# An attentional factorization machine on eight cores: the softmax of the second group in pieces with running maxima, and turns and copies moved

## The chip, the cores and the metric

The kernel runs on the 8 cores of one Trainium2 chip. Each core takes one eighth of the batch, with its own copy of the tables and weights, and no core talks to another. The metric is the device time of the slowest core, in microseconds (us); lower is better.

## The reference, cut to what matters

```python
linear_part = jnp.sum(lin_table[x], axis=1)               # x: 4096 samples, 40 fields each
embd = V_table[x]                                         # 4096 x 40 x 64
pw = embd[:, :, None, :] * embd[:, None, :, :]            # every pair of fields
h = jax.nn.relu(jnp.einsum('bijk,ka->bija', pw, W1) + b1)
scores = jnp.einsum('bija,ao->bijo', h, W2) + b2          # a 40 x 40 table of scores per sample
probs = jax.nn.softmax(scores, axis=2)                    # over each row of the table
weighted_embd = jnp.sum(jnp.sum(probs * pw, axis=2), axis=1)
return jax.nn.sigmoid(linear_part + weighted_embd @ Wf + bf)[:, 0]
```

The scores are symmetric in i and j, so a kernel can compute the 820 pairs with j at most i and mirror them. With Wf pulled inside, a row's result is the sum over j of exp(score - max) times a weighted dot product of two embeddings, divided by the sum of the exponentials.

## The kernel before, in words

A core has 512 samples: 2 **groups** of 256, and in a group 2 halves of 128 samples (one sample per partition once scores are tables). All is float32.

**Gathers.** GpSimd (POOL) issues 160 indirect DMAs (L403), 80 per group, number r of a group bringing one field of one half into `raw`. At most 2 are in flight (FLIGHT): number n waits for the landing of n - 2. A small memset (`filled`, L401) stands ahead of most of them; in the second group, behind the gathers named in SQUARES_AT, a copy of scores stands there instead.

**Units.** The pairs are worked off in 205 **units** of 8 pairs. Of a unit, VectorE (DVE) multiplies embeddings into a ring `prod` of 6 units (L652), TensorE (PE) applies W1 (`hidden`, L463), ScalarE (ACT) applies bias and relu (L622, one instruction per unit), and PE multiplies by W2 (`scores`, L476). The product of unit u waits until `hidden(u - 6)` is done, so DVE runs at most 6 units ahead of PE. Units 0 to 102 are of the first group, the others of the second, whose last 32 units (173 on, the **rectangle**) hold the pairs of fields 0 to 31 with fields 32 to 39.

**Batches.** Scores gather in a PSUM bank over a batch of units (BLOCKS). At a batch's end ACT copies the bank to `stage` (L583), PE turns it (L433), and ACT empties the turned bank into `seq`, a list of pairs (L547 and L540; the last batch straight into the tables, L522). POOL then copies each run of pairs into the symmetric table `square` as a row and as a column (`square_run`, L367 and L368) and, for the rectangle, as blocks (`square_rectangle`, L377 and L378).

**Turns by unit number.** EVENTS places PE's turns ahead of `hidden(u)` of a given unit: `fields` (gathered rows turned into `et`, L429, emptied by ACT at L515), `block` (a batch), `part` (6 per group: dot products of embeddings, L450, fed by ACT's `scaled` at L576 and copied to `gram` by ACT, two copies each, L564) and `gram` (10 per group: L438, copied to `dot` by ACT, L553 and L555). Parts and gram turns share PSUM banks 6 and 7, so a turn waits until the one before it in its bank is emptied.

**Softmax.** PARTS cuts the tables into 8 sets of whole rows. Each goes through max (L676), below (subtract the maximum, L678), the exponential on ACT (L589), sum (L681), dots (L683) and dot sum (L686). Each step is written into DVE's one instruction stream behind the product of a given unit; those at unit NU (205) stand behind the last product. A max waits on the semaphore `squared` for `squares_until(n)`, the number of squares that batch n and those ahead of it give:

```python
if what == "max":
    dve.wait_ge(squared, squares_until(part.n))
```

DVE, like each engine, works through its instructions in their written order, so what stands behind a waiting step waits too. For the first group n is 3: the batch that ends at unit 128 holds the group's last pairs and also the first runs of the second group, and `squares_until(3)` counts both: 40 runs of the first group and 19 of the second, 59 in all. The first 37 squares are written between gathers, and the others behind the last gather, in the order of the runs:

```python
for run in SQUARES[len(SQUARES_AT):]:
    square_run(run)
```

Of the kernel before, what the change touches and what calls it, by code (L numbers as in the profile page):

```python
# [35 lines left out]
BLOCKS = (32, 32, 32, 32, 32, 24, 10, 6, 5)  # L36
# [10 lines left out]
FIELDS_AT = ((0, 2, 8, 18, 32, 46, 50, 55, 63, 78), (90, 98, 100, 106, 111, 120, 130, 140, 151, 158))  # L47
# [5 lines left out]
SQUARES_AT = tuple(range(8, 27)) + tuple(range(44, 62))  # L53
# [16 lines left out]
def attentional_fm(nc, x_idx, lin_first, lin_last, W1, b1, W2, b2, Wf, bf, sorting, out):  # L70
# [8 lines left out]
    LASTQ = UNIT * sum(BLOCKS[:-1])  # L79
# [33 lines left out]
    assert F - EARLY == UNIT and BASE[NB - 4] < RECT < BASE[NB - 3]  # L113

    with ExitStack() as ctx:
# [23 lines left out]
        seq = sb("seq", [P, HALVES, LEAD + LASTQ + GAP])  # L139
# [7 lines left out]
        mx = sb("mx", [P, G, HALVES, F])  # L147
        num = sb("num", [P, G, HALVES, F])
        den = sb("den", [P, G, HALVES, F])
# [21 lines left out]
        direct = sem("direct")  # L171
# [21 lines left out]
        y_ready = sem("y_ready")  # L193
        stored = sem("stored")
# [53 lines left out]

        def samples_of(g, s):
# [39 lines left out]
        class Part:  # L289
            def __init__(self, g, rows, n, first, exp, sums, dots):  # L290
                self.g, self.rows, self.n = g, rows, n
                self.first, self.exp, self.sums, self.dots = first, exp, sums, dots


        R5, R6, R7 = (BASE[n] - RECT for n in range(NB - 3, NB))
# [8 lines left out]
        STEPS = []  # L304
        for number, part in enumerate(PARTS):
            STEPS += [(part.first, number, "max"), (part.first + 1, number, "below"), (part.sums, number, "sum"),
                      (part.dots, number, "dots"), (part.dots + 1, number, "dot sum")]
        STEPS = [s for s in sorted(STEPS, key=lambda s: s[0]) if s[0] < NU] + [
            (NU, n, what) for n in (5, 6, 7) for what in ("max", "below", "sum", "dots", "dot sum")
            if n > 5 or what not in ("max", "below")]  # L310
        ORDER_SOFT = [(number, what) for _, number, what in STEPS]
        ORDER_EXP = sorted(range(len(PARTS)), key=lambda n: (PARTS[n].exp, n))
        assert len(set(ORDER_SOFT)) == len(ORDER_SOFT) == 5 * len(PARTS)

        def soft_at(number, what):
            return ORDER_SOFT.index((number, what)) + 1

        def last_rows(h, up):

            units = range(BASE[NB - 1] + up, NU, 2)  # L320
            src = ps[:, SCORE_BANKS[(NB - 1) % 2], :].rearrange("p (r h u x t) -> p h u t x r", r=FPC, h=HALVES, u=2, x=2)
            return slice(units[0] - RECT, units[-1] - RECT + 1, 2), src[:, h, up, 0:len(units)]
# [8 lines left out]
        def squares_until(n):  # L331

            rectangles = sum(BASE[m + 1] > RECT for m in range(n + 1) if m < NB - 1)
            return len([r for r in SQUARES if last_unit(r) < BASE[n + 1]]) + rectangles

        @block.sync
        def _(sp):


            sp.dma_start(idx[0:CELL, 0, :], x_idx[0, 0:CELL, :]).then_inc(idx_loaded[0], 16)  # L340
            sp.dma_start(idx[0:CELL, 1, :], x_idx[0, CELL:P, :]).then_inc(idx_loaded[1], 16)
            sp.dma_start(idx[CELL:P, 1, 0:FH - HALVES], x_idx[0, CELL:P, HALVES:FH]).then_inc(idx_loaded[1], 16)
# [16 lines left out]
        def _(pool):  # L359
# [10 lines left out]
            def square_rectangle(n):  # L370

                first, end = max(RECT, BASE[n]), BASE[n + 1]
                pool.wait_ge(emptied, done("block", n))
                rows = slice(first - RECT, end - RECT)
                for h in range(HALVES):
                    pairs = seq[:, h, seq_at(UNIT * first):seq_at(UNIT * end)].rearrange("p (i j) -> p i j", j=UNIT)
                    nc.gpsimd.tensor_copy(square[:, 1, h, rows, EARLY:F], pairs)  # L377
                    ins = nc.gpsimd.tensor_copy(square[:, 1, h, EARLY:F, rows].rearrange("p j i -> p i j"), pairs)  # L378
                ins.then_inc(squared, 1)

            fill = 0
            for g in range(G):
                for r in range(FH):
                    number = FH * g + r
                    if r == 0:
                        pool.wait_ge(idx_loaded[2 * g], 16 if g else 32)
                    if g == 0 and r == FH // 2:
                        pool.wait_ge(idx_loaded[1], 32)
# [120 lines left out]
        def _(act):  # L509
            def empty(use):  # L510
# [5 lines left out]
                elif use[0] == "block" and use[1] == NB - 1:  # L516

                    for h in range(HALVES):
                        for up in range(2):
                            rows, src = last_rows(h, up)  # L520
                            to = square[:, 1, h, rows, EARLY:F].rearrange("p t (x r) -> p t x r", r=FPC)
                            ins = nc.scalar.activation(to, src, ACT.Identity, bias=b2_col[:, 0:1])  # L522
                    ins.then_inc(emptied, 1)
                elif use[0] == "block":
                    n = use[1]
                    src = ps[:, bank, :].rearrange("p (r h v t) -> p h t v r", r=FPC, h=HALVES, v=4)
                    for stream, (g, width) in enumerate(STREAMS):
# [8 lines left out]
                        if g:  # L536
                            at = LEAD + GAP + UNIT * (BASE[n] + 2 * first)
                            for h in range(HALVES):
# [5 lines left out]
                        for h in range(HALVES):  # L544
# [4 lines left out]
                    ins.then_inc(emptied, 1)  # L549
# [6 lines left out]
                else:  # L556
# [5 lines left out]
                    for s in range(2):  # L562
                        at = F * (P // 2 * s + b)
                        ins = nc.scalar.copy(gram[0:GP, at:at + F * rows], ps[0:GP, TURN_BANKS[s], 0:F * rows])  # L564
                    ins.then_inc(emptied, 1)
# [19 lines left out]
            def exponential(number):  # L585
                part = PARTS[number]
                act.wait_ge(soft, soft_at(number, "below"))
                for a, b in part.rows:
                    ins = nc.scalar.activation(square[:, part.g, :, a:b, :], square[:, part.g, :, a:b, :], ACT.Exp)  # L589
                ins.then_inc(exp_done, 1)  # L590

            def before(u):
                for n in range(NB):
                    if stage_at(n) == u:
                        take_scores(n)
                for g in range(G):
                    for n in range(len(GRAM_PARTS)):
                        if PARTS_AT[g][n] - 1 == u:
                            scale(g, n)
                if u == NU:  # L600
                    exponential(len(PARTS) - 2)
                for use in events_at(u):
                    empty(use)
                if u == NU:
                    exponential(len(PARTS) - 1)
                for number in ORDER_EXP:
                    if PARTS[number].exp == u < NU:
                        exponential(number)

            act.dma_start(idx[CELL:P, 0, 0:FH - HALVES], x_idx[0, 0:CELL, HALVES:FH]).then_inc(idx_loaded[0], 16)  # L610
# [14 lines left out]
            act.wait_ge(last, 8)  # L625
# [3 lines left out]
        def _(dve):  # L629
# [27 lines left out]
            def softmax_step(number, what):  # L657
                part = PARTS[number]
                g = part.g
                if what == "max":  # L660
                    dve.wait_ge(squared, squares_until(part.n))
                    if part.n == NB - 1:
                        dve.wait_ge(direct, 1)
                elif what == "below":
                    dve.wait_ge(soft, soft_at(number, "max"))
                elif what == "sum":
                    dve.wait_ge(exp_done, ORDER_EXP.index(number) + 1)
                elif what == "dots":
                    dve.wait_ge(emptied, done("gram", g, NET - 1))
                    dve.wait_ge(soft, soft_at(number, "sum"))  # L670
# [117 lines left out]
```

## Time and profile before

| | us |
|---|---|
| median of 3 runs (lowest, highest) | 456.83 (444.68, 459.18) |
| profiled execution, its own time | 446.88 |
| its span on the slowest core (core 0) | 445.2 |
| spans of cores 0 to 7 | 445.2, 441.2, 443.3, 438.4, 437.2, 437.9, 435.5, 438.3 |
| busy on core 0: PE / ACT / DVE / POOL | 372.3 / 295.4 / 292.3 / 247.6 |

The span runs from the first to the last instruction of one core; the time of an execution is 1.7 us above the slowest span. Busy time is a sum over an engine's instructions. In the rows, `x` is a count, the number in brackets is the time that the engine sat idle ahead of the instruction, and the name behind `<-` is what ended that idle time. PEclk is the granted TensorE clock as a share of 2.4 GHz.

### The profile page before, as it was taken

How to read it: one execution, taken by the hardware profiler on the slowest of the kernel's cores; microseconds unless marked ns; L12 is line 12 of the kernel's file. 1: busy time of each engine (PE TensorE's matmuls, PEld its weight loads, DVE VectorE, ACT ScalarE, POOL GpSimd, SP SyncE). 2: the span in 40 equal slices, each digit the busy share in tenths (PEclk: the TensorE clock that was granted, in tenths of full speed). 3: DMA queues.
4: the chain of work that ended last, by engine and by line, in shares of the span. 5: the costliest groups of instructions: out<-in, count | busy, mean ns of one | idle time of the engine just before them, and what ended most of it. 6: DMA issues, size and time to landing. Idle time of an engine off the chain costs nothing.

```text
span 445.2 us, 10803 instructions; the slowest of 8 cores (435.5 to 445.2 us)
## 1 busy us (share of the span) xinstructions
PE 372.3 (84%) x3685; PEld 118.4 (27%) x3685; DVE 292.3 (66%) x395; ACT 295.4 (66%) x367; POOL 247.6 (56%) x448
## 2 busy tenths in 40 slices
PE   0239789899999899999968998969998999999930
PEld 0111222222222122222212212245434553322210
DVE  0315849497798578777763875812648687559975
ACT  1025467777778677787654784756799978888641
POOL 4776767767777677767698998775005000030310
PEclk9999899999999899999996998988999899999995
DMA  2111011111111111111001001110000000000000
GB/s 31 24 19 23 16 19 24 19 19 22 20 21 19 25 18 21 21 18 17 14 16 19 14 13 19 18 23 5 1 2 1 3 4 2 1 1 0 1 1 0
DMA packets 6715, 6.23 MB, mean 14 GB/s; under 512 B 3972, under 2 KB 4104, under 8 KB 6664
## 3 DMA queue, kind: packets, MB, share of 16 engines
q0 software_dynamic: 5120, 5.34, 7.8%
q8 instruction: 31, 0.51, 0.5%
q1 hardware_dynamic: 1464, 0.21, 0.3%
q14 instruction: 20, 0.16, 0.1%
q10 hardware_dynamic: 80, 0.02, 0.0%
HBM read 5.55 MB, written 0.00 MB: 12 GB/s over the span
## 4 chain that ended last, share of the span: by engine, by line
POOL 31%; PE 26%; issue 21%; DMA 12%; DVE 5%; ACT 3%; POOLq 1%; DVEq 0%; ACTq 0%
POOL raw L403 21%; PE ps L463 11%; DMA raw<-lin_first,idx 7%; POOL filled L401 6%; PE ps L450 6%; PE ps L476 5%; DMA raw<-lin_last,idx 4%; POOL square L367 2%; PE ps L438 2%; POOL square L368 2%; DVE prod L652 1%; ACT gram L564 1%; ACT scaled L576 1%; DMA idx<-x_idx 1%; DVE square L678 1%
## 5 line engine op out<-in xcount | busy, mean ns | idle before, releaser
L622 ACT ACTIVATE hid<-ps,b_col 128x1024 f32<-128x1024 f32 x205 | 221.8, 1115 | 81.0 <-PE ps L463 69.2
L463 PE MATMUL ps<-prod,w 64*64 64x512 f32 x1640 | 218.9, 635 | 14.9 <-DVE prod L652 7.5
L652 DVE TENSOR_TENSOR prod<-et 128x1024 f32<-128x1024 f32 (+7 forms) x137 | 126.5, 960 | 62.5 <-PE ps L463 59.7
L652 DVE TENSOR_TENSOR prod<-et,ps 128x1024 f32<-128x1024 f32 (+14 forms) x177 | 123.8, 767 | 37.2 <-ACT et L515 21.1
L476 PE MATMUL ps<-hid,w_slot 128*32 128x512 f32 x820 | 111.4, 612 | 0.1
L403 POOL DMA_INDIRECT raw<-lin_first,idx x80 | 81.7, 1021 | 28.9 <-issue 22.3
L403 POOL DMA_INDIRECT raw<-lin_last,idx x80 | 80.0, 1000 | 24.7 <-issue 21.8
L463 PEld LDWEIGHTS ps<-prod,w 64*64 64x64 f32 x1640 | 53.6, 137 | 130.9 <-issue 127.2
L367 POOL COPY square<-seq 128x2 f32<-128x2 f32 (+34 forms) x77 | 26.4, 343 | 84.0 <-ACT seq L540 83.8
L401 POOL MEMSET filled<- 128x256 f32 x115 | 36.7, 319 | 20.6 <-DMA raw<-lin_first,idx 7.8
L429 PE MATMUL ps<-ident,raw 128*128 128x128 f32 x80 | 15.0, 318 | 32.8 <-DMA raw<-lin_last,idx 31.0
L476 PEld LDWEIGHTS ps<-hid,w_slot 128*32 128x32 f32 x820 | 16.5, 108 | 86.9 <-issue 86.8
L450 PE MATMUL ps<-scaled,et 64*40 64x40 f32 x1024 | 28.0, 280 | 7.8 <-ACT et L515 2.3
L515 ACT COPY et<-ps 128x512 f32<-128x512 f32 x20 | 11.7, 586 | 34.3 <-PE ps L429 19.3
L450 PEld LDWEIGHTS ps<-scaled,et 64*40 64x40 f32 x1024 | 26.2, 195 | 18.5 <-issue 18.4
L368 POOL COPY square<-seq 128x2 f32<-128x2 f32 (+19 forms) x80 | 26.2, 329 | 0.0
L429 PEld LDWEIGHTS ps<-ident,raw 128*128 128x128 f32 x80 | 9.8, 159 | 50.4 <-issue 50.4
L564 ACT COPY gram<-ps 104x480 f32<-104x480 f32 (+1 forms) x24 | 11.1, 515 | 11.8 <-PE ps L450 9.5
L681 DVE TENSOR_REDUCE den<-square 128x20 f32<-128x800 f32 (+3 forms) x8 | 7.9, 987 | 15.1 <-ACT square L589 15.1
L377 POOL COPY square<-seq 128x88 f32<-128x88 f32 (+2 forms) x6 | 5.2, 860 | 18.9 <-ACT seq L540 18.9
L576 ACT ACTIVATE scaled<-et,wf_col 128x480 f32<-128x480 f32 (+1 forms) x24 | 14.5, 658 | 0.0
L438 PEld LDWEIGHTS ps<-ident,gram 104*128 104x128 f32 x80 | 10.4, 201 | 14.9 <-issue 14.9
(45 smaller groups left out, 109.6 us busy)
## 6 DMA issues: line engine op xcount, KB each, us to landing
raw<-lin_first,idx POOLq DMA_INDIRECT x80
raw<-lin_last,idx POOLq DMA_INDIRECT x80
ident<-sorting SPq DMA_DIRECT2D x1, 64.0 KB, 2.1
idx<-x_idx SPq DMA_DIRECT2D x2, 20.0 KB, 3.0
idx<-x_idx SPq DMA_DIRECT2D x1, 40.0 KB, 2.9
w<-W SPq DMA_DIRECT2D x2, 16.0 KB
b_col<-b SPq DMA_DIRECT2D x2, 0.2 KB
w_col<-W SPq DMA_DIRECT2D x2, 0.2 KB
```

Source lines behind the costliest of these rows:

```text
L367: nc.gpsimd.tensor_copy(square[:, g, :, a:f, f], seq[:, :, at:at + n - 1])
L368: nc.gpsimd.tensor_copy(square[:, g, :, f, a:f + 1], seq[:, :, at:at + n]).then_inc(squared, 1)
L401: nc.gpsimd.memset(filled[:], 0.0).then_inc(fills, 1)
L403: nc.gpsimd.indirect_dma_start(out=raw[:, r // HALVES, ROW * (r % HALVES):ROW * (r % HALVES + 1)], out_offset=None, in_=(lin_first, lin_la ...
L429: mm = nc.tensor.transpose(ps[:, bank, P * j:P * (j + 1)], raw[:, FPC * i + j, 1:1 + HALVES * K], ident[:])
L438: mm = nc.tensor.transpose(ps[:, bank, P * j:P * j + GP], gram[0:GP, FPC * i + j:P * F:F], ident[0:GP, 0:GP])
L450: mm = nc.tensor.matmul(ps[at:at + F, TURN_BANKS[s], F * r:F * (r + 1)], samples_of(g, s)[half, :, b + r], scaled[half, n % 2, s, :, r], s ...
L463: mm = nc.tensor.matmul(ps[K * xy:K * (xy + 1), 2 * (u % 2) + h, :], w1[half, :], prod[half, u % RING, BANK * xy:BANK * (xy + 1)], start=T ...
L476: mm = nc.tensor.matmul(ps[32 * c:32 * c + 32, SCORE_BANKS[n % 2], :], w2_slot[:, 32 * t:32 * t + 32], hid[:, u % HRING, BANK * h:BANK * ( ...
L576: nc.scalar.activation(scaled[:, n % 2, s, :, 0:rows], samples_of(g, s)[:, :, b:b + rows], ACT.Identity, scale=wf_col[:, 0:1]).then_inc(sc ...
L622: nc.scalar.activation(hid[:, u % HRING, :], z, ACT.Relu, bias=b1_col[:, 0:1]).then_inc(hid_ready, 1)
L652: ins = nc.vector.tensor_tensor(ring[:, at:at + wide * n].rearrange("p (n c) -> p n c", c=wide), et[:, g, first + wide * a:first + wide * ...
```

## The change

1. **Batches**: BLOCKS ends batches at units 160, 173, 192, 200 and 205 where it had 160, 184, 194, 200 and 205, so that the second group's triangles are complete with batch 5.
2. **Pieces**: the second group's table is cut into 9 pieces by rows and columns (PIECES 4 to 12; the arguments are slot, rows, columns, batch, source, and the units of max and below, of the exponential, of sum, dots and dot sum). Three come from `square`; six, in the rectangle, are read by DVE straight from `seq`, so POOL's rectangle copies and the copy L703 go. Each piece has its own maximum and sums in one of 4 slots; two mergers bring slots to a common maximum (a max over slots, a subtraction, an exponential on ACT, two products, two sums and a copy).
3. **The first group's softmax** starts behind the product of unit 148, where it started behind that of unit 160; its dots start behind unit 169 (were 172), and its division stands behind unit 180 (stood behind the last product).
4. **Second group's steps**: 17 of them stand behind products of units 184 to 200, the others behind the last product (BEHIND).
5. **Turns of fields** of the second group move from units 90, 98, 100, 106, 111, 120, 130, 140, 151, 158 to 98, 101, 104, 109, 116, 125, 137, 149, 158, 163.
6. **Copies**: of the two copies of a part to `gram`, DVE takes one, behind the product 4 units later (COPY_LEAD); PE's next turn waits for both.
7. **Emptying a batch** of units up to 102 is split: ACT does one half of the samples ahead of unit u, the other ahead of u + 1.
8. **Squares**: 3 more are written between gathers (behind gathers 65, 66 and 67), so 40 are; the last batch is emptied into `seq` by two instructions.
9. **First index loads**: two DMAs on SP's queue, 128 partitions each, in place of three on SP's and one on ACT's; three memsets on DVE at the start fill the unused slots.

```diff
-BLOCKS = (32, 32, 32, 32, 32, 24, 10, 6, 5)
+BLOCKS = (32, 32, 32, 32, 32, 13, 19, 8, 5)
-FIELDS_AT = (..., (90, 98, 100, 106, 111, 120, 130, 140, 151, 158))
+FIELDS_AT = (..., (98, 101, 104, 109, 116, 125, 137, 149, 158, 163))
+COPY_LEAD = 4
-SQUARES_AT = tuple(range(8, 27)) + tuple(range(44, 62))
+SQUARES_AT = tuple(range(8, 27)) + tuple(range(44, 62)) + tuple(range(65, 68))
...
-        PARTS = [Part(0, ((0, 10),), 3, 160, 161, 164, 172),
-                 Part(0, ((10, 20),), 3, 162, 163, 166, 174),
-                 Part(0, ((20, 30),), 3, 164, 165, 168, 176),
-                 Part(0, ((30, 40),), 3, 166, 167, 170, 178),
-                 Part(1, ((0, R5),), 5, 192, 194, 198, 200),
-                 Part(1, ((R5, R6),), 6, 203, 202, NU, NU),
-                 Part(1, ((R6, R7),), 7, NU, NU, NU, NU),
-                 Part(1, ((R7, F),), 8, NU, NU, NU, NU)]
+        PIECES = [Piece(0, (0, 10), ALL, 3, "table", 148, 149, 152, 169, 170),
+                  Piece(0, (10, 20), ALL, 3, "table", 150, 151, 154, 171, 172),
+                  Piece(0, (20, 30), ALL, 3, "table", 152, 153, 156, 173, 174),
+                  Piece(0, (30, 40), ALL, 3, "table", 154, 155, 158, 175, 176),
+                  Piece(1, (0, 16), (0, EARLY), 5, "table", 184, 183, 189, 193, NU),
+                  Piece(1, (16, EARLY), (0, EARLY), 5, "table", 186, 185, 191, 195, NU),
+                  Piece(1, LATE, LATE, 5, "table", 188, 187, 192, 197, 197),
+                  Piece(2, (0, R6), LATE, 6, "rows", 200, 198, NU, NU, NU),
+                  Piece(2, LATE, (0, R6), 6, "columns", 200, 198, NU, NU, NU),
+                  Piece(2, (R6, R7), LATE, 7, "rows", NU, NU, NU, NU, NU),
+                  Piece(3, LATE, (R6, R7), 7, "columns", NU, NU, NU, NU, NU),
+                  Piece(2, (R7, EARLY), LATE, 8, "rows", NU, NU, NU, NU, NU),
+                  Piece(2, LATE, (R7, EARLY), 8, "columns", NU, NU, NU, NU, NU)]
+        BEFORE_NU += [(180, ("divide", 0, 0, F))]
+        BEHIND = [(4, "dot sum"), (9, "max"), (10, "max"), (9, "below"), (10, "below"), (5, "dot sum"),
+                  (7, "sum"), (8, "sum"), (7, "dots"), (8, "dots"), (7, "dot sum"), (8, "dot sum"),
+                  (9, "sum"), (10, "sum"), (9, "dots"), (10, "dots"), (9, "dot sum"), (10, "dot sum"),
+                  ("merge", 0, "top"), ("merge", 0, "low"), ("merge", 0, "scale"), ("merge", 0, "add"),
+                  (11, "max"), (12, "max"), (11, "below"), (12, "below"),
+                  ("merge", 1, "top"), ("merge", 1, "low"), ("divide", 1, 0, R7),
+                  (11, "sum"), (12, "sum"), (11, "dots"), (12, "dots"), (11, "dot sum"), (12, "dot sum"),
+                  ("merge", 1, "scale"), ("merge", 1, "add"), ("divide", 1, R7, F)]
+        MERGERS = (((0, F), (1, 4)), ((R7, F), (1, 3)))
...
-            for n in range(NB - 4, NB - 1):
-                square_rectangle(n)
...
             def turn(use):
                 if freed(use):
                     pe.wait_ge(emptied, freed(use))
+                if copied_before(use):
+                    pe.wait_ge(gram_copied, copied_before(use))
...
                     _, g, i = use
                     pe.wait_ge(emptied, done("part", g, len(GRAM_PARTS) - 1))
+                    pe.wait_ge(gram_copied, len(GRAM_PARTS) * (g + 1))
...
+                nc.scalar.copy(gram[0:GP, F * b:F * (b + rows)], ps[0:GP, TURN_BANKS[0], 0:F * rows]).then_inc(emptied, 1)
...
+            def copy_part(g, n):
+                b, rows = GRAM_PARTS[n]
+                dve.wait_ge(turned, done("part", g, n))
...
+                at = F * (P // 2 + b)
+                nc.vector.tensor_copy(gram[0:GP, at:at + F * rows], ps[0:GP, TURN_BANKS[1], 0:F * rows]).then_inc(gram_copied, 1)
...
+            def piece_step(number, what):
...
                 if what == "max":
+                    if piece.source == "table":
+                        dve.wait_ge(squared, squares_until(piece.n))
+                    else:
+                        dve.wait_ge(emptied, done("block", piece.n))
...
                 product(number)
+                for at, use in EVENTS:
+                    if use[0] == "part" and cell + width * n == CELLS * (at + COPY_LEAD + 1):
+                        copy_part(use[1], use[2])
+                while taken < len(BEFORE_NU) and CELLS * (BEFORE_NU[taken][0] + 1) <= cell + width * n:
+                    softmax_step(BEFORE_NU[taken][1])
+                    taken += 1
```

## Rows read from the trace of the kernel before

**Rows 1.** The page's chain that ended last, shares of the span by engine.

```profile
POOL 31%; PE 26%; issue 21%; DMA 12%; DVE 5%; ACT 3%; POOLq 1%; DVEq 0%; ACTq 0%
```

**Rows 2.** ACT's relus (L622): window, length, busy (xcount), PEclk, DMA share, GB/s.

```profile
0.00:289.30 289.30, 159.65 (x149) 0.97 0.13 20
289.30:318.10 28.80, 6.93 (x6) 0.88 0.06 12
318.10:344.20 26.10, 11.15 (x10) 1.00 0.01 2
344.20:366.00 21.80, 7.07 (x6) 0.93 0.01 3
366.00:387.60 21.60, 11.15 (x10) 1.00 0.01 2
387.60:424.80 37.20, 24.73 (x23) 1.00 0.00 1
```

**Rows 3.** PE in order of time: start us, duration us, what; turns of fields.

```profile
235.34 1.08 PE L429 MATMUL ps<-ident,raw 128*128 128x128 f32 x4 [5.14 <-DMA raw<-lin_last,idx]
...
272.34 1.09 PE L429 MATMUL ps<-ident,raw 128*128 128x128 f32 x4 [2.15 <-DMA raw<-lin_last,idx]
```

**Rows 4.** POOL in order of time, second group's gathers and squares.

```profile
232.62 0.97 POOL L403 DMA_INDIRECT raw<-lin_last,idx  x1 [0.16 <-issue]
...
237.60 0.97 POOL L403 DMA_INDIRECT raw<-lin_first,idx  x1 [0.36 <-issue]
...
269.46 1.06 POOL L403 DMA_INDIRECT raw<-lin_last,idx  x1 [0.16 <-issue]
...
298.69 0.95 POOL L403 DMA_INDIRECT raw<-lin_last,idx  x1 [0.27 <-ACT et L515]
...
303.43 1.20 POOL L368 COPY square<-seq 128x22 f32<-128x22 f32 x1
...
306.78 0.21 POOL L368 COPY square<-seq 128x38 f32<-128x38 f32 x1
```

**Rows 5.** POOL's L368 behind the last gather: busy us with count.

```profile
299.60:307.20 7.60, 5.37 (x22) 0.78 0.05 10
```

**Rows 6.** POOL on core 2, its last square of batch 3.

```profile
308.26 0.21 POOL L368 COPY square<-seq 128x38 f32<-128x38 f32 x1
```

**Rows 7.** DVE and ACT in order of time, the first group's softmax.

```profile
316.98 0.98 DVE L676 TENSOR_REDUCE mx<-square 128x20 f32<-128x800 f32 x1
...
331.59 0.87 ACT L589 ACTIVATE square<-square 128x800 f32<-128x800 f32 x1
```

**Rows 8.** PE and ACT around parts of the first group.

```profile
301.14 2.02 PE L463 MATMUL ps<-prod,w 64*64 64x512 f32 x8
...
306.35 1.10 PE L463 MATMUL ps<-prod,w 64*64 64x512 f32 x8
...
306.70 1.02 ACT L564 COPY gram<-ps 104x480 f32<-104x480 f32 x2 [1.09 <-PE ps L450]
...
307.97 2.47 PE L450 MATMUL ps<-scaled,et 64*40 64x40 f32 x94 [0.53 <-ACT gram L564]
```

**Rows 9.** PE and ACT in the last units.

```profile
400.48 1.95 PE L463 MATMUL ps<-prod,w 64*64 64x512 f32 x16
...
403.35 1.95 PE L463 MATMUL ps<-prod,w 64*64 64x512 f32 x16
...
421.55 0.87 ACT L589 ACTIVATE square<-square 128x800 f32<-128x800 f32 x1 [2.10 <-DVE square L678]
```

**Rows 10.** DVE from the last product to the end.

```profile
419.34 1.22 DVE L652 TENSOR_TENSOR prod<-et 128x1024 f32<-128x1024 f32 x1
...
439.06 1.24 DVE L686 TENSOR_REDUCE num<-square 128x26 f32<-128x1040 f32 x1
...
440.82 0.19 DVE L746 TENSOR_TENSOR num<-num,den 128x26 f32<-128x26 f32 x1
441.11 0.32 DVE L748 TENSOR_REDUCE inter<-num 128x4 f32<-128x160 f32 x1
```

More of the change, by code:

```diff
@@ L247, in field_block, with copied_before @@
             return f // FPC if stream == 2 else NET // 2 * stream + f // (2 * FPC)
+        def copied_before(use):
+            return max([len(GRAM_PARTS) * b[1] + b[2] + 1 for b in banks_before(use) if b[0] == "part"], default=0)
         def samples_of(g, s):
@@ L304, in attentional_fm @@
[L304 to L322, printed above, removed]
+        class Piece:
+            def __init__(self, slot, rows, columns, n, source, first, exp, sums, dots, dot_sums):
+                self.slot, self.g, self.rows, self.columns, self.n, self.source = slot, min(slot, 1), rows, columns, n, source
+                self.first, self.exp, self.sums, self.dots, self.dot_sums = first, exp, sums, dots, dot_sums
@@ new lines, in attentional_fm @@
+        BEFORE_NU = []
+        for number, piece in enumerate(PIECES):
+            BEFORE_NU += [(piece.first, (number, "max")), (piece.first, (number, "below")), (piece.sums, (number, "sum")),
+                          (piece.dots, (number, "dots")), (piece.dot_sums, (number, "dot sum"))]
+        BEFORE_NU += [(180, ("divide", 0, 0, F))]
+        BEFORE_NU = [e for e in sorted(BEFORE_NU, key=lambda e: e[0]) if e[0] < NU]
+        BEHIND = [(4, "dot sum"), (9, "max"), (10, "max"), (9, "below"), (10, "below"), (5, "dot sum"),
[6 more added lines that the diff above has]
+                  ("merge", 1, "scale"), ("merge", 1, "add"), ("divide", 1, R7, F)]
@@ new lines, in attentional_fm, with soft_at @@
+        ORDER_SOFT = [key for _, key in BEFORE_NU] + BEHIND
+        MERGERS = (((0, F), (1, 4)), ((R7, F), (1, 3)))
+        ORDER_EXP = sorted([n for n in range(len(PIECES)) if PIECES[n].exp < NU], key=lambda n: (PIECES[n].exp, n)) + [
+            9, 10, ("merge", 0), 11, 12, ("merge", 1)]
+        assert len(ORDER_SOFT) == len(set(ORDER_SOFT)) == 5 * len(PIECES) + 4 * len(MERGERS) + 3
+        assert len(ORDER_EXP) == len(PIECES) + len(MERGERS)
+        def soft_at(*key):
+            return ORDER_SOFT.index(key) + 1
@@ L324, in attentional_fm, with raised @@
+        def raised(what):
+            return ORDER_EXP.index(what) + 1
         SQUARES = [r for r in RUNS if r[4] < UNIT * RECT]
@@ L368, in square_run @@
                 nc.gpsimd.tensor_copy(square[:, g, :, f, a:f + 1], seq[:, :, at:at + n]).then_inc(squared, 1)
[L370 to L379, printed above, removed]
             fill = 0
@@ L509, in _, with halves_apart, empty @@
         def _(act):
-            def empty(use):
+            def halves_apart(use):
+                return use[0] == "block" and CELLS * BASE[use[1]] < STARTS[2]
+            def empty(use, halves=range(HALVES)):
                 act.wait_ge(turned, done(*use))
@@ L583, in take_scores, with exponential @@
                 nc.scalar.copy(stage[:], ps[:, SCORE_BANKS[n % 2], :]).then_inc(scores_staged, 1)
[L585 to L590, printed above, removed]
+            def exponential(what):
+                if what in range(len(PIECES)):
+                    piece = PIECES[what]
+                    act.wait_ge(soft, soft_at(what, "below"))
+                    table = square[:, piece.g, :, slice(*piece.rows), slice(*piece.columns)]
+                else:
+                    rows, slots = MERGERS[what[1]]
+                    act.wait_ge(soft, soft_at("merge", what[1], "low"))
+                    table = low[:, slice(*slots), :, slice(*rows)]
+                nc.scalar.activation(table, table, ACT.Exp).then_inc(exp_done, 1)
             def before(u):
+                if u == NU:
+                    exponential(9)
+                    exponential(10)
                 for n in range(NB):
@@ L670, in softmax_step @@
                     dve.wait_ge(soft, soft_at(number, "sum"))
+                    ins = nc.vector.tensor_tensor(table, table, dot[:, g, a:b, :, c:d].rearrange("p i h j -> p h i j"), ALU.mult)
                 else:
                     dve.wait_ge(soft, soft_at(number, "dots"))
[L673 to L686 removed]
```

195 lines of the change are left out of this document (103 added, 92 removed).

## The prediction, made blind

> **What bounds the kernel now.** I read the chain of waits first. POOL holds 31% of it and DMA 12% [rows 1]: the front is bound by gathers. Counting ACT's relus, one per unit, shows where: unit 149 starts at 289.4, and only 56 units and the turns follow [rows 2]. PE's turns of fields waited 5.14 us for a gather at unit 120 and 2.15 us at unit 140 [rows 3]. From there PE bounds: two units take 2.87 us, 1.435 each [rows 9]; six units with parts take 28.8 us; six with the second group's parts 21.8 us; the ten with gram turns behind each set 26.1 and 21.6 us; the last 23 units 37.2 us [rows 2]. The end is DVE's: from the last product, over at 420.56, to the sum `inter` at 441.11 are 20.55 us, and 4.1 us follow to the span's end [rows 10].
>
> The row that decides lies on POOL behind its gathers, where it looks free. Its last gather starts at 298.69 [rows 4]. Only then come the 22 remaining squares of batch 3 [rows 5], the last over at 306.99 [rows 4], on core 2 at 308.47 [rows 6]. These are the 59 squares that the first max waits for. Before, that max stands behind product 160 and starts at 316.98 [rows 7], 10 us later: the wait costs nothing. In the changed kernel it stands behind product 148. Unit 149 starts at 289.4 even now, and DVE is ahead of PE.
>
> **Part by part, up to the release.** Moved turns of fields: in front of unit 149 they can return at most the two waits of 5.14 and 2.15 us and the slow stretch behind them. Split emptying of batches: shorter ACT bursts, PE waits less. New index loads and the ACT DMA that goes: between -0.5 and +0.5 us at the start, taken as 0; so are three short memsets on DVE, which waits for weights then. All this brings DVE to the max sooner, where it only waits longer: 0 us. What counts is when POOL has written square 59; call it T0.
>
> POOL still has 160 gathers. Of gather 63's start at 269.46, 16 gathers took 29.2 us to gather 79's at 298.69; with DVE standing still, the three from 232.62 to 237.60 took 1.66 each with a square in each [rows 4]. DVE will stand still here: 16 x 1.66 = 26.6 us, the last one at 296.1, its issue over at 297. Squares 38 to 40 now replace memsets between gathers. The other 19 took some 6 us, 1 us of it in one copy of 1.20 us where its neighbours of about that size take 0.2 [rows 4]; now 5 us: T0 = 302. Against it, the gathers up to number 63 have squares between them and DVE beside them, and DVE's standstill at unit 120 goes; each blocked copy costs 1 us, so up to +3. Bounds for T0 are 302 and 308; I take 305, and 306.5 on the latest core (core 2 is now 1.5 later than core 0).
>
> By the Trainium skill, page "SBUF — State Buffer", section "Who interferes with whom", a VectorE instruction with two SBUF inputs holds off a GpSimd instruction that reads SBUF for its whole length, and one with a single input does not. The 1.20 us copy agrees; by the rule alone, with DVE idle, T0 would be 302.
>
> **From T0 to unit 156.** PE has done unit 148 and stands still, since product 149 stands behind max and below of piece 0. DVE restarts with no lead and finds the first group's softmax between its products. Prices: a step over 800 elements 0.98, exponential 0.87 [rows 7], product 1.22 [rows 10], a gram copy half of 1.02, part 2.47, `hidden` 1.10 at 2.4 GHz and 2.02 at the 1.2 GHz that was granted after idling [rows 8], 0.1 to a dependent start. After T0: max, below 2.2; product 149 3.4; 150 4.5; max, below 6.6; 151 and 152 8.9; sum, max, below 11.9; 153 and 154 14.3; only here stands DVE's copy of part 0, over at 14.8. PE did part 0 long ago, but part 1 needs that copy: 14.9 to 17.4. ACT empties it and does exponential 1 (18.9), DVE's sum waits for that, then max, below, product 155, copy 1 at 23.6. Part 2 to 26.2, `hidden(152)`, part 3 to 29.6, exponential 2 to 31.1, sum, product 157, copy 3 at 33.7; part 4 to 36.3, `hidden`, part 5 to 38.2, exponential 3 to 39.5, sum, product 159, copy 5 at 42.0, which the gram turn of unit 156 waits for; unit 156's relu at 43.8. So moving one copy to DVE, meant as 0.5 us less on ACT, here puts PE in step with DVE. I take 44.
>
> **From unit 156 on.** 156 to 165: nine tenths of the 26.1 us [rows 2], 23.5; one turn of fields more (0.6), four exponentials fewer on ACT (4 x 0.87, of which I give PE less than half): 22.5. 165 to 171: 21.8 before; PE waited 0.53 for the two gram copies [rows 8], now side by side: 20.5. DVE's first-group dots (8 x 0.98) fit, as its product and copy need 1.7 of 3.6 us. 171 to 181: 21.6, plus 0.8 for batch 5's turn at unit 177: 22.4. 181 to 204: 37.2 before, less that turn and the wait behind the exponential (ACT sat idle 2.10 [rows 9]): 35. DVE's work from product 184 on is 21 x 1.2 = 25.2 us plus 13.4 for the moved steps (8 over 1024 elements at 1.23, 5 over 128 at 0.3, 4 over 304 at 0.48), 38.6, against PE's 40.8 from unit 178 (3 units with a gram turn at 2.1, 23 at 1.435, two batch turns): barely covered. Max 4 waits for 11 squares of batch 5, about 3 us of POOL from unit 177; DVE gets there at unit 178 to 179: covered within 1 us, and without it every product from 185 on is late. POOL's rectangle copies and L703 gone: off the path. Sum to the last relu: T0 + 144.4.
>
> **The end.** Before, the last product ended 4.2 ahead of 424.8, where the last relu starts; I take 3, as PE waits less. Steps cost 0.16 plus 1.04 ns per element, from 1.24 at 1040 and 0.19 at 26 [rows 10]. Behind the last product stand 46 instructions: the left-over linear sums, dot sums of 4 and 5, pieces 7 to 10: 7.9; merger 0 with its trip to ACT: 3.4; pieces 11 and 12, merger 1, two divisions: 5.0. Together 16.3 where 20.55 stood: 4.2 less, though the last batch's own table is 160 elements and not 1040. The last batch's emptying (two instructions, not four) is ready while merger 0 runs. Then 4.1.
>
> By the Trainium skill, page "VectorE: DVE Perf Modes", section "The TRN2 errata — SBUF-src ops pay a fixed extra latency per instruction", the fixed part is about 150 cycles at 0.96 GHz, paid by each of many small tiles. The two rows give the same 0.16 us. It speaks against the mergers: an estimate by the page is 7.2 us for the 46 without any overlap, and the end would be about 1.5 us longer than my sum.
>
> **The sum.** T0 305 + 144.4 - 3 + 16.3 + 4.1 = 466.8; the latest core's T0 adds 1.5: span 468.3, time 470.0, against 446.88 profiled: 23 us slower. The median of the three runs of before is 456.83, 10 above the profiled execution; the later two fifths run as before, the standstill does not scale, so I add 2: **472**.
>
> **Rivals.** (a) **Copies don't put PE in step**, since DVE wins a lead back before part 1: unit 156 at T0 + 35, so 461. For it: PE and ACT are half idle there; against it: DVE's written order leaves copy 0 behind product 154. Chance 0.15. (b) **DVE is late at the end too**: products 185 to 204 and the steps between don't fit under PE (margin 2.2 us), and the granted clock stays at 1.2 GHz through the parts, `hidden` 0.9 us longer each [rows 8]: +10, so 480. For it: ACT waited 2.10 for DVE there even now [rows 9]. Chance 0.13. (c) **No change**: POOL is early and PE alone bounds. T0 303.5 + 3.4 + 56 x 1.435 (80.4) + 12 parts (1024 matmuls at 2.47 / 94: 26.9) + 20 gram turns at 0.7 (21.6 / 10 less 1.435: 14) + 3.6 for six other turns (half of the slow 1.08 and a little [rows 3]) + 17.4 for the end = 449.2, time 451: nothing here can be skipped, so it is a floor unless T0 falls. Chance 0.06. (d) **Faster**, with one place and one price: the max at product 148 doesn't wait. Then the two gather waits with their slow stretches (10), fields 8 out of the parts (3), gram copies (2), the wait at unit 202 (2) and the end (3 to 4) come in: 427. It decides at square 59: it must be written by about 270, when product 148 ends in that case; the rows have it at 307, with 16 gathers to come. Chance 0.03. The main forecast has 0.63.
>
> **Numbers.** 2% is about what a measurement of this kernel tells from no change. Slower by over 2%: 0.63 + 0.15 + 0.13, less 0.01: 0.90. Within 2%: 0.07. Faster: 0.03. The range takes T0's 302 to 308, case (a) below and part of (b) above: 458 to 485.
>
> **What would show it.** In the changed trace: DVE's first max idle some 30 us with POOL's L368 as releaser; PE idle as long, its clock at half there; 149 relus before T0 and the 150th about 4 us behind it; PE's L450 waiting for DVE's copies; unit 156 near T0 + 44; fields' turns at units 125 and 149 with under 2 us of wait; the stretch from last product to `inter` near 16 us. Wrong would be: no wait at the first max, or gathers that end well before 290.

## The result, and the profile after

The changed kernel takes 473.72 us (median of 4 runs, 472.75 to 478.61), the kernel before 450.75 us beside it (443.57 to 459.18). The ratio is 1.070 (95% interval 1.066 to 1.075): slower by 7%. Executions with one die disturbed are left out of the ratios. The profiled execution has spans of 467.3 to 471.3 us; core 3 is the slowest, and the rows of after are from it.

The busy shares of the changed kernel in 40 slices of 11.8 us (a digit is tenths; PEclk is the granted TensorE clock):

```profile
PE   0438989899999999999899920056789999999880
...
DVE  0334867795987788488784700195365568599985
ACT  1125757777778677977668740053469977897761
POOL 4777777667777777786998987700000300300000
PEclk9999999999999999999989975576789999999995
```

PE, DVE and ACT stop in slice 24 and stand until slice 26 while POOL goes on, and the granted clock falls to half. DVE in order of time shows what it stood for, and POOL what ended it (start us, duration us, then idle time and releaser in brackets):

```profile
265.90 2.44 DVE L678 TENSOR_TENSOR prod<-et 128x1024 f32<-128x1024 f32 x2
304.54 0.99 DVE L710 TENSOR_REDUCE mx<-square 128x20 f32<-128x800 f32 x1 [36.19 <-POOL square L400]
305.63 0.99 DVE L713 TENSOR_TENSOR square<-square,mx 128x800 f32<-128x800 f32 x1
```

```profile
271.84 0.95 POOL L424 DMA_INDIRECT raw<-lin_last,idx  x1 [0.37 <-issue]
...
298.37 0.95 POOL L424 DMA_INDIRECT raw<-lin_last,idx  x1 [0.37 <-issue]
...
304.23 0.20 POOL L400 COPY square<-seq 128x38 f32<-128x38 f32 x1
```

Ahead of the first max, behind product 148, DVE sat idle 36.19 us for the square of 38 elements that ends batch 3, the same copy that ended at 306.99 before [rows 4] and held up nothing. The relus by stretch answer to [rows 2]; the stretches are again units 0 to 148, 149 to 155 and so on (window, its length, busy with count, PEclk):

```profile
0.00:310.00 310.00, 160.58 (x149) 0.94 0.11 19
310.00:349.80 39.80, 7.86 (x7) 0.80 0.01 2
349.80:372.30 22.50, 10.04 (x9) 0.95 0.01 2
372.30:394.10 21.80, 7.01 (x6) 1.00 0.01 3
394.10:417.00 22.90, 11.15 (x10) 1.00 0.01 2
417.00:454.50 37.50, 24.86 (x23) 1.00 0.00 1
```

Unit 149's relu is at 310.07, where it was at 289.4, though unit 148's, at 273.9, was 13 us earlier than on core 0 before. PE behind the standstill: the first `hidden`, then part 0, which finds its banks free, and parts 1, 2 and 4, each held by DVE's copy of the part before:

```profile
307.97 1.98 PE L485 MATMUL ps<-prod,w 64*64 64x512 f32 x8 [32.79 <-DVE prod L678]
...
311.55 2.50 PE L472 MATMUL ps<-scaled,et 64*40 64x40 f32 x96
...
319.34 2.52 PE L472 MATMUL ps<-scaled,et 64*40 64x40 f32 x96 [4.43 <-DVE gram L691]
...
328.35 2.51 PE L472 MATMUL ps<-scaled,et 64*40 64x40 f32 x96 [3.08 <-DVE gram L691]
...
338.97 2.50 PE L472 MATMUL ps<-scaled,et 64*40 64x40 f32 x96 [2.63 <-DVE gram L691]
```

### The profile page after: what moved, and what is told of

It reads as the page before. It is cut to its first block, busy times and chain, and to the rows that moved or that the text cites. A ratio compares the mean times of both kernels' runs of the same rounds, so it can differ in the third digit from the quotient of the medians.

```text
span 471.3 us, 10928 instructions; the slowest of 8 cores (467.3 to 471.3 us)
## 1 busy us (share of the span) xinstructions
PE 372.4 (79%) x3685; PEld 115.0 (24%) x3685; DVE 303.1 (64%) x448; ACT 292.4 (62%) x360; POOL 241.8 (51%) x433
## 4 chain that ended last, share of the span: by engine, by line
PE 60%; issue 11%; DVE 10%; POOL 8%; ACT 5%; DMA 5%; DVEq 0%; POOLq 0%; ACTq 0%
PE ps L485 34%; PE ps L498 16%; POOL raw L424 5%; DVE prod L678 5%; PE ps L472 4%; DMA raw<-lin_last,idx 4%; PE ps L460 3%; PE ps L450 2%; ACT hid L648 2%; POOL filled L422 1%; DVE mx L710 1%; POOL square L400 1%; ACT square L611 1%; DVE den L717 1%; DVE gram L691 1%
## 5 line engine op out<-in xcount | busy, mean ns | idle before, releaser
L678 DVE TENSOR_TENSOR prod<-et 128x1024 f32<-128x1024 f32 (+7 forms) x137 | 124.3, 956 | 29.1 <-ACT et L541 14.1
L498 PE MATMUL ps<-hid,w_slot 128*32 128x512 f32 x820 | 113.6, 620 | 0.4 <-ACT hid L648 0.4
L424 POOL DMA_INDIRECT raw<-lin_last,idx x80 | 84.5, 1056 | 26.5 <-issue 23.6
L485 PEld LDWEIGHTS ps<-prod,w 64*64 64x64 f32 x1640 | 51.2, 136 | 165.9 <-issue 162.6
L472 PE MATMUL ps<-scaled,et 64*40 64x40 f32 x1024 | 26.9, 282 | 11.9 <-DVE gram L691 10.9
L710 DVE TENSOR_REDUCE mx<-square 128x20 f32<-128x800 f32 (+2 forms) x7 | 6.6, 945 | 37.3 <-POOL square L400 37.3
L611 ACT ACTIVATE square<-square 128x800 f32<-128x800 f32 (+4 forms) x13 | 7.9, 615 | 34.7 <-DVE square L713 34.7
L400 POOL COPY square<-seq 128x2 f32<-128x2 f32 (+19 forms) x80 | 24.9, 312 | 0.0
L541 ACT COPY et<-ps 128x512 f32<-128x512 f32 x20 | 11.7, 584 | 20.5 <-issue 14.9
L582 ACT COPY gram<-ps 104x480 f32<-104x480 f32 (+1 forms) x12 | 6.2, 514 | 19.6 <-PE ps L472 19.6
L659 DVE TENSOR_REDUCE linp<-raw 128x2 f32<-128x8 f32 x20 | 3.2, 161 | 22.0 <-DMA raw<-lin_last,idx 22.0
L717 DVE TENSOR_REDUCE den<-square 128x20 f32<-128x800 f32 (+6 forms) x13 | 8.3, 658 | 11.4 <-ACT square L611 11.4
```

Of the source, the lines that this page charges most:

```text
L400: nc.gpsimd.tensor_copy(square[:, g, :, f, a:f + 1], seq[:, :, at:at + n]).then_inc(squared, 1)
L424: nc.gpsimd.indirect_dma_start(out=raw[:, r // HALVES, ROW * (r % HALVES):ROW * (r % HALVES + 1)], out_offset=None, in_=(lin_first, lin_la ...
L472: mm = nc.tensor.matmul(ps[at:at + F, TURN_BANKS[s], F * r:F * (r + 1)], samples_of(g, s)[half, :, b + r], scaled[half, n % 2, s, :, r], s ...
L485: mm = nc.tensor.matmul(ps[K * xy:K * (xy + 1), 2 * (u % 2) + h, :], w1[half, :], prod[half, u % RING, BANK * xy:BANK * (xy + 1)], start=T ...
L498: mm = nc.tensor.matmul(ps[32 * c:32 * c + 32, SCORE_BANKS[n % 2], :], w2_slot[:, 32 * t:32 * t + 32], hid[:, u % HRING, BANK * h:BANK * ( ...
L678: ins = nc.vector.tensor_tensor(ring[:, at:at + wide * n].rearrange("p (n c) -> p n c", c=wide), et[:, g, first + wide * a:first + wide * ...
```

## The experiments

**The theory**: the loss is one wait, of a step moved ahead of squares that POOL writes behind its gathers, and the restart without a lead that follows. **The rivals**: the pieces, mergers and short steps cost it; or the wait is only where some other shortage shows. All times below are spans of the slowest core in a profiled execution, ratios those of timed runs against the kernel before on the same chip.

**1. The first group's softmax moved back** (on the changed kernel; likewise for the other three pieces):

```diff
-        PIECES = [Piece(0, (0, 10), ALL, 3, "table", 148, 149, 152, 169, 170),
+        PIECES = [Piece(0, (0, 10), ALL, 3, "table", 160, 161, 164, 172, 173),
```

> The changed kernel with one part undone: the first group's softmax steps stand again behind units 160 to 179, all else stays changed. Theory (the wait at the first max and the chain behind it are the whole loss): in the changed trace unit 148 starts at 273.9 on core 3; with no wait the parts follow at once, unit 156 near 302 to 308 (31.4 us for units 149 to 156 before, less the turn of fields that moved away, plus a short wait for square 59 at 304), and the rest as in the changed trace (349.9 to 471.3: 121.4): span about 425 to 430, ratio to the kernel before 0.96 to 0.97. Rival (pieces, mergers and the many short steps are what costs): it stays above the kernel before, 447 or more.

Measured: ratio 0.989 (0.981 to 0.996), spans 429.2 to 440.6. On the slowest core (core 5) the first max, now behind product 160, waits 0.63 us:

```profile
313.33 0.99 DVE L710 TENSOR_REDUCE mx<-square 128x20 f32<-128x800 f32 x1 [0.63 <-POOL square L400]
```

Against the changed kernel this is 30.7 us on the slowest core, so the position of these steps is the whole loss and the rival falls: all pieces and mergers are still there. The forecast was 10 us too low for the slowest core, for two reasons. From unit 149 to 156 core 3 took 24.3 us and core 5 took 35.0; see experiment 6 and the last section. And behind unit 156 every core took longer than forecast: units 156 to 171 take 48.8 to 53.8 us where they took 44.3 in the changed kernel, and on the seven other cores the first max waits 5.0 to 10.9 us; see experiment 5.

**2. Only the wait's value changed**: the first group's maxima wait for their own 40 squares.

```diff
-                        dve.wait_ge(squared, squares_until(piece.n))
+                        dve.wait_ge(squared, squares_until(piece.n) if g else F)
```

> The changed kernel, in which the first group's maxima wait for 40 squares (the first group's own) instead of 59; the softmax stays behind unit 148. Theory: T0 moves from 304.5 to the end of square 40, about 280 (it is written behind gather 67), DVE waits about 12 us instead of 36, the chain behind T0 stays (45 us to unit 156): unit 156 at about 325, span about 447, ratio 1.00. Rival (the time goes to the chain and the load of DVE, not to the wait): less than 10 us come back, span over 461.

Measured: ratio 1.013 (1.005 to 1.021), span 449.5. On the slowest core the first max waits 11.7 us for POOL, T0 is 279.8 and unit 156 comes at T0 + 49.4; on core 3 it comes at T0 + 45.4. The span is 2.5 us over the expected one and the ratio a little over the expected 1.00, but 22 us come back without a step having moved. The 19 squares of the other group, which no step of the first group reads and which stand behind the last gather, cost that much.

**3. Only the early softmax, on the kernel before**:

```diff
-        PARTS = [Part(0, ((0, 10),), 3, 160, 161, 164, 172),
+        PARTS = [Part(0, ((0, 10),), 3, 148, 149, 152, 169),
```

> The kernel before with this alone of the change: the first group's softmax steps stand behind units 148 to 155 (dots behind 169 to 175). Theory: the first max waits for square 59 at about 303 to 307, DVE restarts without a lead; ACT does both gram copies, so no copy of DVE's puts PE in step: unit 156 at T0 + 35 to 38, 20 to 24 us later than the 320.8 of before: span 465 to 469, ratio 1.045 to 1.055. Rival (the early steps cost only together with the copies on DVE): under 10 us lost, ratio below 1.025.

Measured: ratio 1.039 (1.032 to 1.046), span 463.9: a little under the expected ratio. The max waits 27.1 us; T0 is 306.8 and unit 156 at T0 + 34.6. So the wait needs nothing else of the change, and without copies on DVE the restart is 11 us shorter. The wait (us in total, times, longest):

```profile
DVE mx L676 <- POOL square L368: 27.1, 1, 27.1
```

**4. Both gram copies on ACT again**, on the changed kernel:

```diff
-                    nc.scalar.copy(gram[0:GP, F * b:F * (b + rows)], ps[0:GP, TURN_BANKS[0], 0:F * rows]).then_inc(emptied, 1)
+                    for s, signal in ((0, gram_copied), (1, emptied)):
+                        at = F * (P // 2 * s + b)
+                        nc.scalar.copy(gram[0:GP, at:at + F * rows], ps[0:GP, TURN_BANKS[s], 0:F * rows]).then_inc(signal, 1)
```

> The changed kernel with both gram copies of a part on ACT again; the softmax stays behind unit 148. Theory: T0 as in the changed kernel (304.5), but unit 156 at T0 + 35 to 38 instead of + 45.4, since PE no longer waits for a copy that stands behind DVE's late products: 7 to 10 us less, of which units 165 to 171 give back up to 1: span 462 to 465, ratio 1.05. Rival (PE waits for DVE's products anyway, so the copies' place is worth nothing): within 2 us of the changed kernel's 471.

Measured: ratio 1.036 (1.030 to 1.043), span 460.6, T0 307.4, unit 156 at T0 + 32.3. The wait is as long (37.5 us), but parts follow each other in 4 us with 0.6 us of wait:

```profile
314.49 2.50 PE L472 MATMUL ps<-scaled,et 64*40 64x40 f32 x96
...
318.48 2.49 PE L472 MATMUL ps<-scaled,et 64*40 64x40 f32 x96 [0.63 <-ACT gram L584]
...
322.76 2.50 PE L472 MATMUL ps<-scaled,et 64*40 64x40 f32 x96
```

The copy's place costs 13 us in the restart: more than the 7 to 10 expected. The span is 10.7 us shorter, as T0 is 2.9 us later here.

**5. Does that place cost where DVE has a lead?** Experiments 1 and 4 together:

> The changed kernel with the first group's softmax behind units 160 to 179 again, and both gram copies on ACT. With no restart from a standstill DVE keeps a lead of 5 units, so theory (the copies on DVE cost only where DVE has no lead) expects nothing: within 3 us of the same kernel with DVE's copies (440.6 on its slowest core, 429 to 436 on most). Rival (DVE's copies cost in any place, 13 us as in the kernel that stands still): some 10 us less, span 425 to 430. A second rival: ACT is now the later one in the parts, 0.5 us for each of 12 parts, 5 us more.

Measured: ratio 0.985 (0.976 to 0.995), span 434.7, against 0.989 with DVE's copies on another chip: the intervals overlap, so the ratios don't tell the two apart. The traces do, and the expectation of nothing was wrong. Units 156 to 171 take 46.1 to 46.5 us on every core here and 48.8 to 53.8 in experiment 1, where PE waits 1.4 to 6.4 us for DVE's copies. In experiment 1 seven cores wait 5.0 to 10.9 us at the first max, which eats the lead; core 5, with a wait of 0.63 us, takes 48.8 us too, so the softmax steps close ahead of the parts seem to use up lead as well. Here the max waits as long (up to 11.0 us), and with the copies on ACT that costs next to nothing. And where DVE has the copies, the softmax stands 4 units earlier and no max waits (the first kernel of experiment 7), the stretch takes 45.6 to 46.1 us. So the place costs where DVE's lead is used up, as the theory has it, but a softmax behind unit 160 doesn't leave it that lead. Experiments 2 and 4 together:

> The changed kernel with both gram copies on ACT and the first group's maxima waiting for 40 squares; the softmax stays behind unit 148. If the two costs add, T0 is near 280 (278.4 to 281.1 with the 40 squares alone), unit 156 comes 32 to 35 us later (T0 + 32.3 with the copies on ACT alone), 313 to 315, and the rest takes the 121.4 us of the changed kernel: span 434 to 437, ratio 0.98. If the parts now fall beside gathers and PE's instructions come slowly there, as on core 5 of the kernel with the softmax moved back (35.0 us from unit 149 to 156, 24.3 on core 3), single cores lie 5 to 10 us above that.

Measured: ratio 0.989 (0.981 to 0.998), spans 427.0 to 436.0. The two costs add: on cores 4 to 7 T0 is 273.6 to 276.7, unit 156 comes at T0 + 32.3 to 32.5 as in experiment 4, and the spans are 427.0 to 430.0. On the slowest core, core 0, T0 is 278.5 and unit 156 comes at 315.2, T0 + 36.7; see experiment 6. That its 436.0 is inside the forecast is in part luck, as 4 us of it come from there.

**6. Only the turns of fields, on the kernel before**, FIELDS_AT alone as in the change:

> The kernel before with this alone of the change: the second group's turns of fields at the later units. Theory: the waits of 5.14 and 2.15 us for gathers and the slow stretches behind them go, unit 149 starts at 276 to 280 instead of 289.4; the parts run without the turn of fields between them (3 us); the first max behind product 160 begins to wait a little for square 59 (305 to 309): span 434 to 438 (ratio 0.975 to 0.985). Rival (the gathers only stall elsewhere, and POOL is slowed by a DVE that no longer stands still): under 3 us gained.

Measured: 439.13 us median beside 443.05, the scatter too wide for an interval; spans 422.7 to 437.3, the slowest inside the forecast of 434 to 438; the medians lie 3.9 us apart, less than was forecast. Unit 149 starts at 272 to 282 where it started at 283 to 289. This is what the change had in hand and lost. The first max behind product 160 now waits up to 12.3 us, and units 156 to 165 take 23.9 us on the cores with a wait of 4.1 to 11.3 us as on core 1, which has none: here a lead hides it. On cores 0 to 3, though, units 149 to 156 take 30 to 34 us, on cores 4 to 7 25 to 26. PE on core 3 and on core 7:

```profile
282.72 1.32 PE L450 MATMUL ps<-scaled,et 64*40 64x40 f32 x42
284.44 1.49 PE L450 MATMUL ps<-scaled,et 64*40 64x40 f32 x48 [0.39 <-issue]
286.30 0.41 PE L450 MATMUL ps<-scaled,et 64*40 64x40 f32 x6 [0.38 <-issue]
286.54 1.69 PE L463 MATMUL ps<-prod,w 64*64 64x512 f32 x8
```

```profile
280.84 2.50 PE L450 MATMUL ps<-scaled,et 64*40 64x40 f32 x96
283.14 1.06 PE L463 MATMUL ps<-prod,w 64*64 64x512 f32 x8
```

The same part is 3.99 us on one core and 2.50 on the other, with gaps of 0.4 us for which no wait is to be seen, and `hidden` behind it takes 1.69 us for 1.06. The granted clock is 0.61 on core 3 from 286 to 290 us, and 1.00 on core 7 through units 149 to 156: the gaps cost more than their own length.

**7. Towards a version that beats both.** The softmax at 156 with 40 squares and copies on DVE:

> The changed kernel, copies on DVE, with the first group's softmax behind units 156 to 176 and its maxima waiting for 40 squares. Square 40 is over at 278 to 281 and product 156 comes later than that, so no max waits and DVE keeps its lead: no standstill and no lockstep. Against the kernel with the softmax at 160 and 59 squares the steps are spread away from the second group's parts (units 165 to 171 took 24.9 us there, 21.9 in the changed kernel): 2 to 4 us less, span 429 to 437, ratio 0.975 to 0.985. Rival: the 0.63 us wait there was all, and nothing is gained (440).

Measured: 440.47 us median beside 443.05, no interval, spans 424.0 to 438.6. By its slowest core, one of those with gaps in its parts, little is gained over experiment 1. Units 165 to 171 came down as expected, to 21.8 to 22.2 us, and the four cores without gaps take 424.0 to 427.0 us where the four without gaps took 429.2 to 436.3 in experiment 1. The second group's exponentials later, on experiment 5's first kernel with 40 squares:

```diff
-                  Piece(2, (0, R6), LATE, 6, "rows", 200, 198, NU, NU, NU),
+                  Piece(2, (0, R6), LATE, 6, "rows", 200, 201, NU, NU, NU),
```

> The changed kernel with the first group's softmax behind units 160 to 179, its maxima on 40 squares, both gram copies on ACT, and the second group's exponentials 1 to 3 units later on ACT (185, 187, 189 and 201 instead of 183, 185, 187 and 198). In the trace with the earlier places ACT sits idle 0.60 and 0.97 us ahead of the two exponentials at unit 198, which takes 3.8 us instead of 1.9. Theory: ACT's wait at unit 198 and those near 185 go, units 181 to 204 take 35 to 36 us instead of 37.3: 1.5 to 2.5 us less than with the earlier places (434.7 profiled, ratio 0.985), ratio 0.98. Rival: DVE bounds this stretch, and the wait comes back as PE's wait for products: nothing gained.

Measured: units 181 to 204 take 36.5 us instead of 37.3 (35 to 36 were expected), and the ratio is 0.990 (0.984 to 0.996): no gain to be measured. The same with later parts (`PARTS_AT` 157 to 162 and 173 to 178, `GRAM_AT` behind each, fields 8 at 156, dots 4 units later):

> The same with the parts and gram turns of both groups 7 units later (parts of the first group at units 157 to 162) and the dots 4 units later. Units 149 to 156 took 26 us on cores 4 to 7 but 32 to 36 us on cores 0 to 3 where the parts ran beside the last gathers, and 26.7 on all cores where the parts ran behind them. Theory (parts beside gathers are slow on cores 0 to 3): with parts from about 290 on, half of them lie behind the last gather at 300 to 307, cores 0 to 3 gain 3 to 5 us, ratio 0.97. Rival (that was chance, or dots and gram turns late in the kernel cost as much): same as the kernel beside it, or 3 us more.

Measured: ratio 0.983 (0.976 to 0.990), the lowest of the study, 436.83 us at the fastest (experiment 5's first kernel reached 436.23 on another chip). Its interval overlaps those of experiments 1 and 5. The idle gaps in the parts of cores 0 to 3 shrink as the theory has it, from 1.1 to 2.2 us to at most 1.0. But the 3 to 5 us expected there don't come: in the timed runs behind the ratios the slowest of cores 0 to 3 is some 1 us faster than with the later exponentials alone, and cores 4 to 7, which never had gaps, are some 5 us slower (near 430 and not 425).

## Why the prediction was right, point by point

The forecast was 472 with a range of 458 to 485 and 0.90 for slower; 473.72 was measured. Against the profiled execution the sum was 470.0 for 472.9.

| step | predicted | measured (core 3) |
|---|---|---|
| T0, square 59 over | 305; latest core 306.5 | 304.5; latest core 304.5 |
| gathers 63 to 79 | 26.6 | 26.5 |
| T0 to unit 156 | 44 | 45.4 |
| 156 to 165 | 22.5 | 22.5 |
| 165 to 171 | 20.5 | 21.8 |
| 171 to 181 | 22.4 | 22.9 |
| 181 to 204 | 35 | 37.5 |
| last product ahead of the last relu | 3 | 5.1 |
| last product to `inter` | 16.3 | 17.7 |
| `inter` to the end | 4.1 | 4.1 |

The path and its two costs, the wait and the restart, are as forecast. That the total is within 2 us is in part luck. The terms are off by -2.1 to +2.5 us, with the latest core's T0 2.0 us below the 306.5 priced for it, and their errors cancel down to 3 us. The 2 us added for executions other than the profiled one hide a part of these: the measured median is only 0.8 us above the profiled execution. From profiled to profiled execution the change lost 26.0 us where 23 were forecast.

**The wait.** Reading that a step moved ahead of square 59 waits for it, on rows that POOL's idle look hides, was the decision, and experiments 1 to 3 show it from three sides. Gather 63 came 2.4 us later than before, within the 3 us allowed for a DVE that no longer stands still at unit 120; the latest core was not later than the one priced.

**The restart.** Parts 1, 2 and 4 were forecast at T0 + 14.9, 23.7 and 33.8; they began at 14.8, 23.8 and 34.4. Experiment 4 priced the copy at 13 us where rival (a) stood 9 below. `hidden` took 2.0 us at first, at a granted clock of 0.50, the 1.2 GHz level, after 32.79 us of idle PE. One step was wrong and cost nothing: "PE did part 0 long ago". Part 0 stands behind unit 149 and ran at T0 + 7.0; since DVE's copy of it stands behind product 154 all the same, part 1 came when it was forecast.

**165 to 171 was mis-sized by 1.3 us**: against the kernel before, the two copies side by side gave nothing back. With both on ACT the stretch takes 22.8 us (experiment 4), so DVE's copy does give back 1.0 us; what else of the change takes as much again is not shown.

**181 to 204 was mis-sized by 2.5 us**, the step "covered". DVE's lead was 3 to 4 units there, not 6, so the exponentials at unit 198 came before their inputs, ACT waited, and PE waited for ACT's relus:

```profile
443.63 0.46 ACT L611 ACTIVATE square<-square 128x304 f32<-128x304 f32 x1 [0.92 <-DVE square L713]
445.08 0.46 ACT L611 ACTIVATE square<-square 128x304 f32<-128x304 f32 x1 [0.99 <-DVE square L713]
...
446.79 2.10 PE L485 MATMUL ps<-prod,w 64*64 64x512 f32 x16 [1.59 <-ACT hid L648]
```

I had checked DVE's sum against PE's and not the place of each exponential. This holds back relus and not products, so the last product came 2 us further ahead of the last relu, which gives most of that back. Experiment 7 moved these exponentials: from unit 181 to `inter`, forecast at 48.3 us, the changed kernel took 50.2, experiment 5's first kernel 49.8, and the same with later exponentials 48.6. Their place explains 1.2 us; the rest is not traced.

**The end was mis-sized by 1.4 us**: DVE, that much earlier, waited for batch 7 to be emptied. The short steps themselves cost what the two rows gave; merger 0 with its trip to ACT took 3.3 us:

```profile
452.65 0.59 DVE L710 TENSOR_REDUCE mx<-seq 128x16 f32<-128x128 f32 x2 [1.84 <-ACT seq L558]
...
458.50 0.43 DVE L739 TENSOR_REDUCE top<-mx 128x80 f32<-128x240 f32 x1 [0.17 <-DVE num L724]
...
461.90 0.47 DVE L710 TENSOR_REDUCE mx<-seq 128x10 f32<-128x80 f32 x2
```

Of the two rules of the Trainium skill, the one of "SBUF — State Buffer", section "Who interferes with whom", agrees with this trace: with DVE still, squares 41 to 59 took 5.1 us, none over 0.24, while beside DVE's products a square of 52 elements at 240.25 took 1.21. The fixed part per instruction of "VectorE: DVE Perf Modes", section "The TRN2 errata — SBUF-src ops pay a fixed extra latency per instruction", is there in each short step (0.21 us for 52 elements); two that don't depend on each other start 0.13 us apart, so a pair pays less than twice. Less the wait of 1.84 us the stretch took 15.8 us; the estimate by the page, without any overlap, was 17.8, the sum by rows 16.3.

**The pieces do pay, a little.** With the wait gone, `inter` comes 12.5 us behind the last unit's relu in experiment 5 and 16.2 in experiment 6 (core 1 of both), where units 171 to 181 take 22.8 and 21.6: 2.5 us net.

## What to carry to other kernels

Before moving a step forward in one engine's order, look up when the thing that it waits for is written, on the engine that writes it, behind everything queued there; an engine with a free look may be late with exactly that. A wait for a count of everything so far includes work that the step doesn't read: 19 needless squares, which stood behind the last gather, cost 22 us. Behind a standstill an engine has no lead, and each hand-over written for an engine that runs ahead turns into a wait of its own. A shorter wait that only eats the lead does the same in part (experiment 1).

## What the hardware showed beyond what was expected

PE idled for 0.25 to 0.5 us at a time inside a part in every kernel whose parts ran beside the gathers, and only on the cores of one die. Summed over the first group's parts this is 0.7 to 2.5 us on cores 0 to 3 and nothing on cores 4 to 7 in experiment 6, but 0.3 to 2.8 us on cores 4 to 7 and nothing on cores 0 to 3 in experiment 1, which ran on another chip. Experiment 2, on the chip of experiment 1, has them on cores 4 to 7 too; experiments 5 and 7 have them on cores 0 to 3, and the kernel before has 0.8 to 1.0 us of them on cores 0 to 2. With the parts behind the last gather (the changed kernel, experiments 3 and 4) no core had one. Units 149 to 156 lose more than the gaps: 29.9 to 34.4 us on the cores with gaps in experiment 6, 25.2 to 25.8 on those without, and on core 3 the granted clock was down to 0.5 to 0.7 in the stretches behind the gaps (280 to 283, 286 to 290 and 295 to 300 us). The gaps are put down to "issue", and their cause was not tried: that instructions reach PE late while gathers are in flight would fit and is not shown. Together with the time at which unit 149 starts they decide which core is the slowest, and the slowest core of the best versions stays 9 to 15 us above the fastest.
